# Attention's 784 keys as 6 tiles of 128 and a shared rest of 16, in place of 7 tiles of 112

**Trace summary.** How to read it: one execution, slowest core, us unless ns; L and a number is a source line. 1 busy time by engine, 2 the same in 40 slices (tenths; PEclk the granted TensorE clock), 3 DMA queues, 4 the chain that set the end, 5 groups by cost and what they waited for, 6 DMA issues and landing times.

```text
span 1496.0 us, 53539 instructions
## 1 busy us (share of the span) xinstructions
PE 1385.8 (93%) x23330; PEld 788.7 (53%) x23330; DVE 1142.4 (76%) x2461; ACT 1053.1 (70%) x1468; POOL 408.9 (27%) x300
## 2 busy tenths in 40 slices
PE   2999899999979999898999999999999999999996
PEld 1556466668853545454545455455554545545552
DVE  7778465556878888787879788888887888878863
ACT  3654477766632787777777777777777777877886
POOL 1410111101413215142251523505233151523110
PEclk9999999999987999999999999999999999999998
DMA  9000777750044173534637355372543636346322
GB/s 220 19 2 7 129 125 126 125 89 2 6 104 110 8 119 39 97 60 77 119 21 131 46 91 107 32 132 28 109 79 58 129 14 129 57 80 118 24 21 29
DMA packets 59266, 112.86 MB, mean 75 GB/s; under 512 B 20600, under 2 KB 45432, under 8 KB 58904
## 3 DMA queue, kind: packets, MB, share of 16 engines
q1 hardware_dynamic: 59032, 109.44, 44.3%
HBM read 54.23 MB, written 26.10 MB: 54 GB/s over the span
## 4 chain that ended last, share of the span: by engine, by line
PE 40%; DVE 21%; issue 14%; DMA 12%; SPq 7%; ACT 4%; POOL 2%; ACTq 0%; POOLq 0%; DVEq 0%
PE ps L1111 16%; DVE arena L1595 14%; DMA arena<-arena 7%; PE ps L1190 7%; PE ps L1016 6%; PE ps L989 4%; SPq L461 3%; ACT arena L904 2%; DMA k_dram<-arena 2%; PE ps L1034 2%; PE ps L1084 2%; PE ps L1170 2%; DVE bn L1310 1%; SPq L425 1%; POOL arena L652 1%
## 5 line engine op out<-in xcount | busy, mean ns | idle before, releaser
L1595 DVE TENSOR_REDUCE arena<-ps 128x1 f32<-128x392 f32 x1600 | 810.8, 559 | 156.8 <-PE ps L1111 156.4
L904 ACT ACTIVATE arena<-ps 112x784 f32<-112x784 f32 x896 | 698.2, 825 | 190.8 <-PE ps L1111 188.3
L1111 PE MATMUL ps<-arena 112*32 112x392 bf16 (+2 forms) x13312 | 696.2, 334 | 37.8 <-DVE arena L1595 17.9
L1111 PEld LDWEIGHTS ps<-arena 112*32 112x32 bf16 (+2 forms) x13312 | 358.0, 95 | 431.1 <-issue 117.9
L1190 PE MATMUL ps<-arena 112*32 112x392 f32 x3584 | 378.9, 493 | 0.3 <-ACT arena L904 0.3
L652 POOL TENSOR_TENSOR arena<-arena 128x784 f32<-128x784 f32 x31 | 57.9, 1869 | 561.5 <-DMA arena<-arena 561.5
L1016 PE MATMUL ps<-arena 96*64 96x392 f16 x1536 | 146.8, 334 | 8.8 <-ACT arena L783 8.4
L783 ACT ACTIVATE arena<-ps,arena 128x784 int16<-128x784 f32 x128 | 115.6, 912 | 48.9 <-PE ps L1016 46.3
L1190 PEld LDWEIGHTS ps<-arena 112*32 112x32 f32 x3584 | 114.6, 110 | 39.1 <-ACT arena L904 1.0
L1016 PEld LDWEIGHTS ps<-arena 96*64 96x64 f16 x1536 | 84.0, 110 | 60.6 <-ACT arena L783 21.5
L1517 DVE TENSOR_SCALAR arena<-arena 128x784 f16<-128x784 int16 x128 | 55.7, 435 | 78.2 <-ACT arena L783 76.6
(11 more groups left out here) (130 smaller groups left out, 951.7 us busy)
## 6 DMA issues: line engine op xcount, KB each, us to landing
arena<-arena SPq DMA_DIRECT2D x256, 84.2 KB, 2.8
arena<-q_dram SPq DMA_DIRECT2D x64, 294.0 KB, 4.8
arena<-k_dram SPq DMA_DIRECT2D x64, 294.0 KB, 4.6
q_dram<-arena SPq DMA_DIRECT2D x48, 196.0 KB, 6.7
k_dram<-arena SPq DMA_DIRECT2D x48, 196.0 KB, 4.1
x<-x_in SPq DMA_DIRECT2D x8, 784.0 KB, 21.0
out<-x SPq DMA_DIRECT2D x16, 392.0 KB, 5.2
arena<-arena SPq DMA_DIRECT2D x124, 49.0 KB, 6.0
```

Of the source, the lines that this page charges most:

```text
L904: nc.scalar.activation(probs[w % 2][:, 2 * pair:2 * pair + 2, :], two(2 * place, rows=slice(0, TT)), ACT.Exp).then_inc(s_taken, 1)
L1111: last = nc.tensor.matmul(to[at:end, :], stationary[:, at:end], moving, start=start, stop=stop, tile_position=(0, at))
L1595: v.tensor_reduce(mx[img % 2][:, c, unit:unit + 1], ps[:, max_bank(n), 0:CH], AX.X, ALU.max).then_inc(s_mf, 1)
```

**Starting point.**

| | us |
|---|---|
| median of 3 runs | 1494.92 |
| the profiled execution, its own time | 1497.84 |
| its span in the profile | 1496.0 |
| PE (TensorE matmul) busy | 1385.8 (93%) |
| PEld (weight load) busy | 788.7 (53%) |
| DVE (VectorE) busy | 1142.4 (76%) |
| ACT (ScalarE) busy | 1053.1 (70%) |
| POOL (GpSimd) busy | 408.9 (27%) |

**Reference program.**

```python
xs = xn.reshape(B, C, H * W).transpose(0, 2, 1)
qkv = (xs @ w_proj.T + b_proj).reshape(B, H * W, N_HEADS, 3 * D_K)
q, k, v = jnp.split(qkv, 3, axis=-1)
attn = jnp.einsum('bihk,bjhk->bijh', q, k) * D_K ** 0.5
attn = jax.nn.softmax(attn, axis=2)
h = jnp.einsum('bjhk,bijh->bihk', v, attn)
h = h.reshape(B, H * W, N_HEADS * D_K) @ w_out.T + b_out
h = h * jax.nn.sigmoid(h)
h = h + xs
```

**Modification.** The keys are now in 6 tiles of 128, which start at key 16, and a rest of the first 16 keys. The rest is one unit (number 12) for both query halves and all four heads: each head's 16 keys, with the next 16 beside them, are a column tile of 32, and their exponentials go to `probs_rest`. The rest is weighed on 32 x 32 tiles against `v_rest`, whose rows 16 to 31 of each head are zeros. That gives 6 x 4 + 1 = 25 units, each with a unit of maxima, and still 14 weighings an image, at units given by a table. Their number of matmuls is the same. The values of the rest are taken out of PSUM by four copies more per pair of images. The statistics of pairs 13 to 15 move from the third layer's end into image 0 of attention, and the group norm's small steps are spread over more images.

```diff
-NU = NT * NH
-NW = NU // 2
+KT = 128
+NKT = T // KT
+KREST = T - NKT * KT
+NU = NKT * NH + 1
+U_REST = NU // 2
+NW = 2 * (NKT + 1)
...
-        vs = [part([TT, NT, NH, 2 * DK]) for _ in range(4)]
+        vs = [part([KT, NKT, NH, 2 * DK]) for _ in range(4)]
+        v_rest = part([128, 4, 2 * DK])
-        probs = [part([TT, NH, CH]) for _ in range(2)]
+        probs = [part([KT, NH, CH]) for _ in range(2)]
+        probs_rest = part([128, 2, CH])
...
-        NO_MAX = 0, 4, 22
-        assert NU - len(NO_MAX) == NM
+        assert NU == NM
...
-        U_LAST = [nth_max(u + 1) for u in range(NU)].index(NM - AHEAD)
+        U_LAST = NM - AHEAD - 1
...
-        def weighed(u):
-            return (u - 3) // 2 if u % 2 else None
-        U_ACC0 = 2 * (NT - 1) + 3
+        WEIGHED = {1: -1, 3: 0, 5: 1, 7: 2, 9: 3, 11: 4, 13: 5, 14: 6, 15: 7, 16: 8, 18: 9, 20: 10, 22: 11, 24: 12}
+        U_ACC0 = 14
...
+                for h in range(NH):
+                    rows = slice(32 * h, 32 * h + KREST)
+                    src = ps[rows, 2 * place + 1, 256:384].rearrange("p (i h d) -> p i h d", i=2, h=NH, d=DK)
+                    last = nc.scalar.activation(v_rest[rows, first:first + 2, 0:DK], src[:, :, h, :], ACT.Copy)
...
             def scores(s, u, place):
+                q, k = qs[s % 4], ks[s % 4]
+                if u == U_REST:
+                    for c in range(2):
+                        for h in range(NH):
+                            last = nc.tensor.matmul(ps[32 * h:32 * (h + 1), 2 * place + c, 0:CH], k[0:ROWS_ALL, h, 0:32],
+                                                    q[0:ROWS_ALL, h, c * CH:(c + 1) * CH], start=True, stop=True,
+                                                    tile_position=(0, 32 * h))
+                else:
+                    c, jt, pair = tile_of(u)
+                    at = KREST + jt * KT
+                    for j in range(2):
+                        h = 2 * pair + j
+                        last = columns(ps[:, 2 * place + j, 0:CH], KT, k[0:ROWS_ALL, h, at:at + KT],
+                                       q[0:ROWS_ALL, h, c * CH:(c + 1) * CH])
...
             def weigh(s, w):
+                    if w in (NKT, NKT + 1):
+                        last = nc.tensor.matmul(ps[rows, BANK_ACC, 0:CH], v_rest[rows, s % 4, :],
+                                                probs_rest[rows, c, :], start=(c == 1), stop=(c == 0),
+                                                tile_position=(32 * h, 32 * h))
...
-                dve.wait_ge(s_v2, 2 * (q + 1))
-                stats(q)
+                if q < LATE_STATS:
+                    dve.wait_ge(s_v2, 2 * (q + 1))
+                    stats(q)
...
+                    if s == 0 and u in (18, 20, 22):
+                        p = LATE_STATS + (u - 18) // 2
+                        dve.wait_ge(s_v2, 2 * (p + 1))
+                        stats(p)
```

More of the change, by code:

```diff
@@ L268, in build @@
         AHEAD = 10
-        NO_MAX = 0, 4, 22
-        assert NU - len(NO_MAX) == NM
-        def nth_max(u):
-            return sum(k not in NO_MAX for k in range(u))
+        assert NU == NM
         def has_qk(s):
@@ L285, in has_max @@
         def has_max(s, u):
-            return u not in NO_MAX and s + 1 + (nth_max(u) + AHEAD) // NM < B
+            return s + 1 + (u + AHEAD) // NM < B
         U_Q, U_K, U_V, U_OUT = 2, 4, 4, 22
         U_RECIP = 6
-        U_LAST = [nth_max(u + 1) for u in range(NU)].index(NM - AHEAD)
+        U_LAST = NM - AHEAD - 1
         U_MT = U_LAST + 2
@@ L316, in build, with tile_of, weigh_of @@
         BANK_ACC, BANK_MAX, MAX_BANKS = 4, 5, 3
-        def weighed(u):
-            return (u - 3) // 2 if u % 2 else None
-        U_ACC0 = 2 * (NT - 1) + 3
+        WEIGHED = {1: -1, 3: 0, 5: 1, 7: 2, 9: 3, 11: 4, 13: 5, 14: 6, 15: 7, 16: 8, 18: 9, 20: 10, 22: 11, 24: 12}
+        U_ACC0 = 14
+        def tile_of(u):
+            c = int(u > U_REST)
+            jt, pair = divmod(u - c * (U_REST + 1), 2)
+            return c, jt, pair
+        def weigh_of(c, jt):
+            return jt if c == 0 else NKT + 2 + jt
         def max_units(s, u=0):
-            return NM + AHEAD + NM * s + nth_max(u)
+            return NM + AHEAD + NM * s + u
         def units_before_t(img):
@@ L395, in build @@
         PRODUCTS = {12: "q", 13: "k", 14: "v"}
-        EARLY_MAX = {16: (0,), 17: (1, 2), 18: (3,)}
+        EARLY_MAX = {16: (0,), 17: (1,), 18: (2, 3)}
         EARLY_CHUNKS = 8
@@ L601, in _ @@
             pool.wait_ge(s_sumx, NP)
+            pool.wait_ge(s_v2, 2)
+            link(nc.gpsimd.memset(v_rest[:, :, :], 0.0))
+            for h in range(NH):
+                link(nc.gpsimd.memset(v_rest[32 * h:32 * h + KREST, :, DK:2 * DK], 1.0))
             for q in range(8):
@@ L608, in _ @@
                     link(last)
-                    for t0, t1 in ((0, 4), (4, NT)):
+                    for t0, t1 in ((0, 3), (3, NKT)):
                         last = nc.gpsimd.memset(vs[q - 4][:, t0:t1, :, :], 1.0)
@@ L834, in l2 @@
                         act.wait_ge(s_ones, 1)
-                        take_v(n, 0, vs[0], vs[1])
+                        take_v(n, 0, 0)
                 if p == 1:
@@ L851, in take_k, with take_v @@
                                      scale=1.0).then_inc(s_taken, 1)
-            def take_v(n, place, a, b):
+            def take_v(n, place, first):
                 act.wait_ge(s_s, n + 1)
-                for k, (t0, t1) in enumerate(((0, 4), (4, NT))):
-                    src = ps[0:TT, 2 * place + k, 0:(t1 - t0) * 128].rearrange(
+                for k, (t0, t1) in enumerate(((0, 4), (4, NKT))):
+                    src = ps[:, 2 * place + k, 0:(t1 - t0) * 128].rearrange(
                         "p (t i h d) -> p i t h d", i=2, h=NH, d=DK)
-                    for im, to in enumerate((a, b)):
-                        last = nc.scalar.activation(to[:, t0:t1, :, 0:DK], src[:, im], ACT.Copy)
+                    for im in range(2):
+                        nc.scalar.activation(vs[first + im][:, t0:t1, :, 0:DK], src[:, im], ACT.Copy)
+                for h in range(NH):
+                    rows = slice(32 * h, 32 * h + KREST)
+                    src = ps[rows, 2 * place + 1, 256:384].rearrange("p (i h d) -> p i h d", i=2, h=NH, d=DK)
+                    last = nc.scalar.activation(v_rest[rows, first:first + 2, 0:DK], src[:, :, h, :], ACT.Copy)
                 last.then_inc(s_taken, 1)
@@ L892, in l3 @@
                     elif what == "v":
-                        take_v(n, place, vs[(s + 2) % 4], vs[(s + 3) % 4])
+                        take_v(n, place, (s + 2) % 4)
                     elif what == "out":
@@ L898, in l3 @@
                     else:
-                        w, pair = divmod(what, 2)
                         act.wait_ge(s_s, n + 1)
[L901 to L905, removed]
+                        if what == U_REST:
+                            if s >= 1:
+                                act.wait_ge(s_pv, NW * (s - 1) + NKT + 2)
+                            nc.scalar.activation(probs_rest[:, :, :], two(2 * place), ACT.Exp).then_inc(s_taken, 1)
+                        else:
+                            c, jt, pair = tile_of(what)
+                            f = c * NKT + jt
+                            if f >= 2:
+                                act.wait_ge(s_pv, NW * s + weigh_of(*divmod(f - 2, NKT)) + 1)
+                            elif s >= 1:
+                                act.wait_ge(s_pv, NW * (s - 1) + weigh_of(1, NKT - 2 + f) + 1)
+                            nc.scalar.activation(probs[f % 2][:, 2 * pair:2 * pair + 2, :], two(2 * place), ACT.Exp
+                                                 ).then_inc(s_taken, 1)
                         if what == 1 and s >= 1:
                             take_heads(s - 1, 1, NW * s)
-                        if what == 18 and s == 2:
+                        if what == 20 and s == 2:
                             roots("3b")
-                        if what == 18 and s == 4:
+                        if what == 20 and s == 5:
                             roots("4b")
                         if what == U_ACC0:
-                            take_heads(s, 0, NW * s + NT)
+                            take_heads(s, 0, NW * s + NKT + 1)
             l3_steps(l3)
@@ L1156, in v_product @@
             def v_product(place, halfway=lambda: None):
-                for t in range(NT):
-                    if t == NT // 2:
+                for t in range(NKT):
+                    if t == NKT // 2:
                         halfway()
-                    last = columns(ps[:, 2 * place + t // 4, (t % 4) * 128:(t % 4 + 1) * 128], TT,
-                                   xs[:, t * TT:(t + 1) * TT], P("wv"))
+                    at = KREST + t * KT
+                    columns(ps[:, 2 * place + t // 4, (t % 4) * 128:(t % 4 + 1) * 128], KT, xs[:, at:at + KT], P("wv"))
+                for h in range(NH):
```

(55 more changed lines are left out.)

**After the run.** Faster: a run takes 1.5% less time than it did.

The kernel after takes 1474.84 us (median of 4 runs, 1472.4 to 1476.59), the kernel before 1494.5 us (4 runs). The ratio is 0.9853, with a 95% interval of 0.9835 to 0.9872: about 20 us less, against 29 us forecast. The profiled execution of after took 1472.4 us, its span is 1470.6 us against 1496.0 us, so this pair of traces shows 25.4 us.

The account below looks back on a forecast made before the run. The prediction took VectorE to set the pace of attention's plain units, with TensorE close behind. From 1495 us it took 27 us for the removed units and 2 us for the moved statistics: 1466 us, range 1446 to 1492 us.

Parts of the forecast that it names:

- The main cause: In attention, three units without a maximum go, and with them 24 score matmuls, about 1.0 us of TensorE an image.
- ScalarE has room: In attention, the three removed exponentials of 0.83 us an image are on an engine with time to spare.
- 0.85 us net an image, 27 us over 32: Attention's gain from the removed score matmuls, about 1.0 us an image, after some is given back.
- the 0.15 us taken off the 1.0: Given back in attention: VectorE has no lighter unit to catch up in, and units 13 to 16 weigh in a row.
- sized all 14 weighings alike: In attention, the 14 weighings of an image stay, each eight matmuls as before, 0.67 to 0.83 us in the row.
- VectorE sets the pace in the plain units, TensorE is close behind: In attention's units with two maxima of 0.50 us each, VectorE needs 1.0 us a unit and TensorE nearly as much.
- 2 us from the moved statistics: Three pairs' statistics leave the lead-in for image 0, saving 2 us of their 3.4 us.
- The other side: Stalls of 1.2 us an image on TensorE outweigh the 1.0 us saved: about 1502 us; slower by over 0.5% had chance 0.12.

**Why the prediction was right, and what it had wrong.**

The forecast was 1466 us (1446 to 1492), faster; measured were 1474.84 us, 0.9853 of the time before.

**The main cause was named rightly.** It was said that the 24 score matmuls of the three removed units are what goes, 1.0 us of TensorE an image, and that ScalarE has room, so that its three exponentials do not count. With these matmuls alone put back into the changed kernel (its exponentials still at 25 an image) it took 1488.93 us, ratio 0.9968: 17 of the 20 us came back. In the stage where all products run (images 8 to 27), the odd images went from 29.43 us to 28.42 with the change, and to 29.22 with the matmuls put back.

The times alone do not rule ScalarE out. Three exponentials more in the changed kernel cost 13 us (0.9943), though that run also holds score banks longer than the kernel before did; and in the kernel before, neither the scores nor the exponentials left out alone changed the time (0.9995 and 0.9986). The traces of these two runs decide it: a pair of units of which one has no maximum took 1.66 us before, still 1.66 without the exponentials, and 1.49 without the scores.

**Mis-sized: "0.85 us net an image, 27 us over 32".** It is a term of TensorE's work, and it holds in every second image only; the 0.15 us taken off the 1.0 were not worked out from anything. The odd images gave 1.0 us, the even ones, which also hold the products for v and the output, took 34.21 us before and 34.21 after. In the half of a pair of images that runs from an odd image's reciprocals of the softmax denominators to those of the next image, the single DMA queue needs about 30.5 us (30.37 before, 30.59 after): it stores q, passes the maxima through DRAM, stores and stacks k, and then sends the denominators, for which VectorE waits while TensorE stands behind it. That wait was 0.86 us on average before, 1.30 after, and 0.33 with the matmuls put back: it takes up what TensorE saves. No run moved a DMA, so the queue as the cause is read from traces of eleven kernels and not from a change of the queue. With the scores and exponentials of the three units cut down in the kernel before, the odd images lost the 0.5 us that TensorE was spared, the even ones nothing, and the time fell by 3 us only (0.9979). With the reciprocals moved two units later, for every image, the wait moved with them and the kernel was no faster (0.9881). The forecast took the period of an image for a mean over equal images and did not ask what the two kinds wait for.

**Missed: what the form of the rest costs.** The forecast sized all 14 weighings alike. The two of the rest of 16 keys run on 32 x 32 tiles, and three of the four changes to these tiles and back cost about 0.12 us each, 0.34 us an image. With the rest weighed on tiles of 128 rows and the same number of matmuls, the kernel took 1464.17 us (0.9806), 7 us less, with intervals that overlap a little (0.34 us over 32 images would be 11, by this estimate). The Trainium skill (TensorEngine Tiling (Array Packing), Key Properties) states that changing the tiling mode drains TensorE; this case's traces agree, with the next matmul 0.79 us after the start of such a weighing in place of 0.66 us.

**Missed, in the other direction: the images 4 to 6.** The diff spreads the second half of the group norm's small steps over more images; the forecast gave that nothing. Before, images 4, 5 and 6 took 39.8, 29.2 and 36.8 us, after 33.3, 30.5 and 32.8 us, 9.2 us less; three times the 1.0 us of matmuls would be 3.0 of it. The timeline of before shows VectorE with 2.7 us of such steps (618.01 to 620.67) and TensorE behind it:

```profile
618.01 0.20 DVE L1334 RECIPROCAL tmp<-root 128x10 f32<-128x10 f32 x1
...
620.67 1.98 DVE L1595 TENSOR_REDUCE arena<-ps 128x1 f32<-128x392 f32 x4
621.28 0.35 PE L1135 MATMUL ps<-arena 112*32 112x392 bf16 x4 [2.29 <-DVE arena L1595]
...
622.13 1.54 PE L1190 MATMUL ps<-arena 112*32 112x392 f32 x8
```

Behind this wait TensorE's granted clock stood at half (1.2 GHz) for 3.4 us, from 621.8, and eight matmuls of a weighing took 1.54 us in place of 0.83. But that is not all of it. In the kernel before with the exponentials of the three units without a maximum left out, the clock stayed up in these images, and they took 104.1 us together; in the changed kernel with the matmuls put back, so with as many matmuls, they took 98.5 us. So 5 to 6 us come with the spread steps, although no run changed these steps alone. It fits that the whole kernel with the matmuls put back was still 5 us faster than the one before. This part is luck for the forecast: without it the gain would have been about 15 us by this estimate, on a sum of 29.

**Wrong: VectorE sets the pace in the plain units, TensorE is close behind.** It is the other way round. With each maximum over half of its elements (358 in place of 558 ns) the plain pairs of units stayed at 2.00 us. (The kernel took 16 us less, 1456.52 us, but most of that lies in the even images, where VectorE catches up faster behind its wait, and before attention's second image.) The even start of the maxima, 0.50 us apart without a gap, was no proof, as both engines need 2.0 us for a pair. This helped the sum, since a saving of TensorE could count at all.

**Wrong: 2 us from the moved statistics.** With three pairs' statistics back at the end of the third layer and nothing else changed, the time did not rise (0.9842): attention began 5.7 us later and its first image took 3.5 us less.

**The other side** was to be four weighings in a row, the accumulator's copy and the small copies of v, 1.2 us an image or 0.2 us net (over 32 images that is about 1501 us, not the 1502 that was written). The odd images, which have the row and the copy, became 1.0 us shorter in spite of them. The copies of v do show, in the even images, with two waits of TensorE of about 0.4 us each, but there the wait for the denominators follows, and it was not measured apart.

**What to carry to other kernels.**

Where steps alternate, take the period apart by kind of step before multiplying a saving by their number: a chain of DMAs in one queue can fix the length of one kind, and then only the other kind pays out. A saving that comes back out of a changed kernel when it is put back, and does nothing when it is taken from the kernel before, is a sign of such a floor or of a stand-in that is not free; look for the wait that grew, and for the length of the single unit, which tells two engines apart where the total does not. And when two engines need the same time for a unit, back-to-back instructions on one do not tell which is the limit; shorten one and look at the pair's period.

**What the runs showed of the hardware.**

- Weighing on 32 x 32 tiles between matmuls on tiles of 112 or 128 rows cost TensorE about 0.12 us at three of four changes (0.79 against 0.66 us from the start of one such weighing to the next matmul). Without the four changes an image the kernel took 7 us less, of 1475.
- Two bf16 matmuls of 8 columns on the same tile took 0.16 us of TensorE's time, where four of 392 columns on four tiles of 32 columns take 0.17 us together: two stand-ins for eight full ones saved only half.
- A second exponential of 0.82 us on the same score banks, in three units of 25, cost 13 us over the run, on an engine that was busy 68% of the span; almost all of the three exponentials taken away before saved nothing that can be measured (0.9986).
- After a wait of about 2 us in the middle of dense work TensorE's granted clock could stand at half for 3.4 us: behind waits of 2.29 us (to 621.28) and 2.05 us (to 1125.83) before, 1.97 us (to 1233.45) after. Other waits of such length had no fall behind them. A run that leaves work out can lose its gain this way: without the scores of three units the clock fell in four even images.
- VectorE's maximum over 392 elements started every 0.50 us, though its mean length is 558 ns: neighbours overlap.
